# The first expert step of a routed feed-forward layer in two halves, with earlier row addresses and one scatter less

### Which function is being tuned?

```python
logits = jnp.einsum('bsd,de->bse', x, gate_w) + gate_b
probs = jax.nn.softmax(logits, axis=-1)
top_probs, top_idx = jax.lax.top_k(probs, 2)
top_probs = top_probs / jnp.sum(top_probs, axis=-1, keepdims=True)
...
h1 = jnp.einsum('bsd,edh->bseh', x, w1)
h2 = jnp.einsum('bsd,edh->bseh', x, w2)
hidden = jax.nn.silu(h1) * h2
expert_out = jnp.einsum('bseh,eho->bseo', hidden, w3)
return jnp.einsum('bseo,bse->bso', expert_out, dispatch)
```

### What does the change do?

The four tiles of the first step are worked on as two halves of two tiles, in banks of PSUM of their own (`turn_first`, `up_first`, `turn_hidden_first`, `down_first` on TensorE and their counterparts on the other engines), and the order of the second and third step on TensorE and VectorE is laid out anew around it. The streaming matmuls before and within the first step are left out, 54 instead of 50 stand ahead of the stage. Sync engine and ScalarE queue each load two of the four tiles of the first two steps, at addresses computed ahead of the wait for the rows; ScalarE does one small Silu ahead of it as well. The last of the 144 scatters, of a tile that is never filled (at most 143 are), is not issued. `ago` counts one more on the even semaphores, as the first step now raises them twice.

```diff
-            first = sp.value_load(tile_table[0:1, 0:1], min_val=0, max_val=RADIX * RADIX - 1)
+            first = [places(sp.value_load(tile_table[0:1, 2 * q:2 * q + 1], min_val=0, max_val=RADIX * RADIX - 1))
+                     for q in range(2)]
             wait(sp, pads_written, 16 * NE)
             wait(sp, rows_sent, 128 * NG)
...
-                        if isinstance(i, int) and q == 0:
+                        if isinstance(i, int) and q < 2:
                             if v:
                                 continue
-                            packed = first
+                            at = first[q]
...
+            def round_(i, first=0, last=4):
+                for q in range(first, QB):
 
                     wait(pool, *ago(o_ready, i, q, 0))
                     passed_by(pool)
...
+                    scatter(q, range(last if q == QB - 1 else 4))
+
+            for h in range(2):
+                wait(pool, o_ready[0], h + 1)
+                passed_by(pool)
+                scatter(0, (2 * h, 2 * h + 1))
+            round_(0, first=1)
+            with pool.Fori(1, NQ // QB - 1) as i:
+                round_(i)
+            round_(NQ // QB - 1, last=3)
...
-            keep_streaming(ps_z[:, 0, :], 50)
+            keep_streaming(ps_z[:, 0, :], 54)
...
-                if isinstance(i, int) and i == 0 and q:
+                if isinstance(i, int) and i == 0 and q > 1:
                     keep_streaming(ps_g0[:], 2)
...
-                    keep_streaming(ps_g1[:], 3 if q == 0 else 2)
+                    keep_streaming(ps_g1[:], 2)
...
+            def round_first():
+                experts = {q: experts_of(q) for q in range(2)}
+                turn_first(0)
+                turn_first(1)
+                up_first(0, experts[0])
+                up_first(1, experts[0])
+                turn_hidden_first(0)
+                turn(0, 1)
+                down_first(0, experts[0])
+                turn_hidden_first(1)
+                up(0, 1, experts[1], (0, 1))
+                down_first(1, experts[0])
+                up(0, 1, experts[1], (2, 3))
+                turn(0, 2)
+                turn_hidden(0, 1)
...
-            turn(0, 0)
-            keep_streaming(ps_g1[:], 2)
-            round_(0, first=True)
+            round_first()
...
-            packed = act.value_load(tile_table[0:1, 1:2], min_val=0, max_val=RADIX * RADIX - 1)
+            first = []
+            for q in range(2):
+                packed = act.value_load(tile_table[0:1, 2 * q + 1:2 * q + 2], min_val=0, max_val=RADIX * RADIX - 1)
+                first += [(q, 2 + w, (((packed >> (RADIX_BITS * w)) & (RADIX - 1)) * P).with_bounds(
+                    min_val=0, max_val=NE * REG + (NE - 1) * P)) for w in range(2)]
+            act.activation(rs_c[:, 0, 0:1], eps_col[:], ACT.Silu)
             wait(act, pads_written, 16 * NE)
             wait(act, rows_sent, 128 * NG)
...
+            for q, u, r in first:
+                act.dma_start(x_rows[:, q, u, :], sorted_rows[bass.ds(r, P), :]).then_inc(x_loaded[q], 16)
...
+            def take_first():
+
+                wait(dve, x_loaded[0], 64)
+                for h in range(2):
+                    us = slice(2 * h, 2 * h + 2)
+                    whole, high = x_rows[:, 0, us, 0:D], x_parts[:, 0, us, 0, :]
...
             N = NQ // QB
-            take_rows(0, 0)
+            take_first()
             take_rows(0, 1)
+            hid_first(0)
+            hid_first(1)
+            weigh_first(0)
+            weigh_first(1)
+            take_rows(0, 2)
             round_(0, first=True)
```

More of the change, by code:

```diff
@@ L47, in lm_tower_kernel @@
     assert NE * (REG // P + 1) <= RADIX and REG % P == 0
-    assert S == P and NQ <= HALF and D == HALF and H * DH == 2 * P and NG * GB == NB and NQ % QB == 0 and NE == 16 and NB * D <= NE * 2 * HID
+    assert S == P and NQ <= HALF and D == HALF and H * DH == 2 * P and NG * GB == NB and NQ % QB == 0 and TOPK * NTOK % P == 0 and NE == 16 and NB * D <= NE * 2 * HID
     with ExitStack() as ctx:
@@ L303, in ago @@
         def ago(s, i, q, d):
-            return s[(q - d) % 2], i * (QB // 2) + (q - d) // 2 + 1
+            n = i * (QB // 2) + (q - d) // 2 + 1
+            if (q - d) % 2 == 0 and (not isinstance(n, int) or n > 0):
+                n = n + 1
+            return s[(q - d) % 2], n
         def row(ap):
@@ L393, in _, with places @@
             wait(sp, table_ready, 1)
-            first = sp.value_load(tile_table[0:1, 0:1], min_val=0, max_val=RADIX * RADIX - 1)
+            def places(packed):
+                return [(((packed >> (RADIX_BITS * w)) & (RADIX - 1)) * P).with_bounds(
+                    min_val=0, max_val=NE * REG + (NE - 1) * P) for w in range(2)]
+            first = [places(sp.value_load(tile_table[0:1, 2 * q:2 * q + 1], min_val=0, max_val=RADIX * RADIX - 1))
+                     for q in range(2)]
             wait(sp, pads_written, 16 * NE)
@@ L403, in load_rows @@
                     for v in range(2):
-                        if isinstance(i, int) and q == 0:
+                        if isinstance(i, int) and q < 2:
                             if v:
                                 continue
-                            packed = first
+                            at = first[q]
                         else:
[L410 to L414, removed]
+                            at = places(sp.value_load(tile_table[0:1, bass.ds(i * (2 * QB) + 2 * q + v, 1)],
+                                                      min_val=0, max_val=RADIX * RADIX - 1))
+                        for w, r in enumerate(at):
                             sp.dma_start(x_rows[:, q, 2 * v + w, :], sorted_rows[bass.ds(r, P), :])\
@@ L423, in _ @@
             for q in range(QB):
-                wait(sp, rows_out[q], 64 * (NQ // QB))
+                wait(sp, rows_out[q], 64 * (NQ // QB) - 16 * (q == QB - 1))
             for c, at in enumerate(CHUNKS):
@@ L629, in _, with scatter @@
             send(NG - 1, 0, 8)
-            with pool.Fori(0, NQ // QB) as i:
-                for q in range(QB):
+            def scatter(q, us):
+                for u in us:
+                    pool.indirect_dma_start(
+                        expert_out,
+                        bass.IndirectOffsetOnAxis(ap=ends[:, q, u, 1:2].bitcast(U32), axis=0),
+                        y_rows[:, q, u, :], None).then_inc(rows_out[q], 16)
+            def round_(i, first=0, last=4):
+                for q in range(first, QB):
                     wait(pool, *ago(o_ready, i, q, 0))
                     passed_by(pool)
[L636 to L640, removed]
+                    scatter(q, range(last if q == QB - 1 else 4))
[7 more added lines that the diff above has]
+            round_(NQ // QB - 1, last=3)
         @block.tensor
@@ L1056, in turn @@
                 passed_by(pe)
-                if isinstance(i, int) and i == 0 and q:
+                if isinstance(i, int) and i == 0 and q > 1:
                     keep_streaming(ps_g0[:], 2)
-                wait(pe, x_split, 2 * (i * QB + q) + 2)
+                wait(pe, x_split, 2 * (i * QB + q) + 4)
                 passed_by(pe)
@@ L1095, in down @@
                 wait(pe, *ago(o_ready, i, q, 2))
+                if isinstance(i, int) and i == 0 and q == 1:
+                    wait(pe, o_ready[0], 2)
                 passed_by(pe)
@@ L1104, in at, with at_next @@
                 return (i, q) if q >= 0 else (i - 1, q + QB)
-            def round_(i, first=False, last=False):
-                experts = {-1: experts_of(i * QB - 1)} if not first else {}
-                for q in range(QB):
[L1109 to L1115, removed]
+            def at_next(i, q):
+                return (i, q + 1) if q + 1 < QB else (i + 1, 0)
@@ new lines, in turn_first, with up_first @@
+            def turn_first(h):
+                wait(pe, x_split, 2 * h + 2)
+                for j in range(2):
+                    last = pe.transpose(ps_g[h][:, j * P:(j + 1) * P],
+                                        x_parts[:, 0, 2 * h + j, :, :].rearrange("p i f -> p (i f)"), ident[:])
+                last.then_inc(xt_psum[0], 1)
+            def up_first(h, experts):
+                wait(pe, xt_ready[0], h + 1)
+                for j in range(2):
+                    for part in (ew12_high, ew12):
+                        last = mm(ps_scores[:, h, j * 2 * HID:(j + 1) * 2 * HID],
+                                  x_t[:, 0, 2 * h + j, :].bitcast(F32R),
+                                  part[:, bass.ds(experts[2 * h + j] * (2 * HID), 2 * HID)].bitcast(F32R),
+                                  start=(j == 0 and part is ew12_high))
+                last.then_inc(up_psum[0], 1)
@@ new lines, in turn_hidden_first, with down_first @@
+            def turn_hidden_first(h):
+                wait(pe, xt_ready[0], h + 1)
+                wait(pe, hid_ready[0], h + 1)
+                for j in range(2):
```

(90 more changed lines are left out.)

### Where does the old version spend its time?

One profiled execution on the slowest core, in us unless ns is written; L12 is line 12 of the kernel. 1 busy time (PEld: TensorE's weight loads), 2 busy tenths in 40 slices (PEclk: granted clock), 3 DMA queues, 4 the chain that ended last, 5 costly groups with the idle time before them and its releaser, 6 DMA issues.

```text
span 677.4 us, 15578 instructions
## 1 busy us (share of the span) xinstructions
PE 571.1 (84%) x3943; PEld 443.8 (66%) x3944; DVE 411.4 (61%) x1133; ACT 353.9 (52%) x851; POOL 377.7 (56%) x484
## 2 busy tenths in 40 slices
PE   3879999999999999999999998887987888889700
PEld 2557877777777777777777776535666676668500
DVE  4665887877877887787787787623433334333205
ACT  1346876786686686686676685303433334332300
POOL 6621244744744754654664545451777777777750
PEclk9969999999999999999999999997999979795955
DMA  3940110210210210220120000022252222220028
GB/s 76 188 77 1 32 47 11 56 45 10 55 47 8 55 49 7 55 51 13 46 59 12 16 25 23 21 54 46 59 178 60 58 60 57 57 49 28 26 74 317
DMA packets 74755, 37.43 MB, mean 55 GB/s; under 512 B 54054, under 2 KB 66726, under 8 KB 74598
## 3 DMA queue, kind: packets, MB, share of 16 engines
q1 hardware_dynamic: 63382, 25.44, 16.8%
q0 software_dynamic: 8704, 9.06, 4.1%
q10 hardware_dynamic: 2640, 2.58, 1.2%
HBM read 22.73 MB, written 14.32 MB: 55 GB/s over the span
## 4 chain that ended last, share of the span: by engine, by line
PE 64%; DVE 16%; issue 9%; ACT 5%; DMA 3%; POOL 2%; DVEq 1%; SPq 0%; ACTq 0%; POOLq 0%
PE bank L647 22%; PE ps_z L647 17%; PE ps_scores L647 10%; PE bank L828 3%; PE bank L1090 3%; PE bank L1062 3%; PE bank L863 2%; PE bank L718 2%; ACT probs_t L1274 2%; DMA ew_high<-expert_out 1%; ACT g_sb L1242 1%; POOL expert_out L637 1%; PE bank L695 1%; DVE parts_t L1625 1%; DVE lg L1757 1%
## 5 line engine op out<-in xcount | busy, mean ns | idle before, releaser
L637 POOL DMA_INDIRECT expert_out<-y_rows,ends x144 | 139.8, 971 | 61.8 <-issue 40.4
L593 POOL DMA_INDIRECT sorted_rows<-rows,slot_u x120 | 120.2, 1002 | 47.5 <-issue 38.1
L457 POOL TENSOR_TENSOR weighted<-rel_sb,adj_f 128x512 f32<-128x512 f32 x16 | 24.1, 1506 | 90.9 <-PE bank L695 90.7
L647 PE MATMUL ps_z<-v_odd,probs_t 128*128 128x66 f32 x496 | 60.8, 275 | 0.0
L647 PEld LDWEIGHTS ps_z<-v_odd,probs_t 128*128 128x128 f32 x496 | 58.7, 191 | 0.6
L1274 ACT ACTIVATE probs_t<-bank 128x512 f32<-128x512 f32 x64 | 38.1, 597 | 30.2 <-PE bank L828 28.1
L1436 ACT ACTIVATE x_t<-bank 128x512 fp32r<-128x512 f32 x36 | 21.5, 597 | 59.3 <-PE bank L1062 59.3
L1257 ACT ACTIVATE v_odd<-bank 64x128 f32<-64x128 f32 x128 | 35.2, 275 | 26.3 <-PE bank L647 25.1
L647 PE MATMUL bank<-ew_sb,probs 128*128 x288 | 45.4, 307 | 1.3 <-ACT probs L1442 0.9
L1653 DVE TENSOR_REDUCE row_max<-ps_scores 128x16 f32<-128x1024 f32 x32 | 39.0, 1218 | 12.0 <-PE ps_scores L647 12.0
L1957 DVE TENSOR_TENSOR g_sb<-probs_t,ps_scores 128x512 f32<-128x512 f32 x18 | 12.4, 688 | 54.9 <-ACT probs_t L1449 54.9
(11 more groups left out here) (274 smaller groups left out, 1497.8 us busy)
## 6 DMA issues: line engine op xcount, KB each, us to landing
pads<-sorted_rows SPq DMA_DIRECT2D x142, 33.0 KB
rel_sb<-_fside_BSS_rel_dist_dram SPq DMA_DIRECT2D x32, 128.0 KB
ids_sb<-in_x_dram SPq DMA_DIRECT2D x16, 200.0 KB
expert_out<-y_rows,ends POOLq DMA_INDIRECT x144, 2.2
ew<-in_L_ffn_w_dram SPq DMA_DIRECT2D x4, 512.0 KB, 9.9
out_dram<-resid SPq DMA_DIRECT2D x32, 64.0 KB
resid<-out_dram ACTq DMA_DIRECT2D x1, 2048.0 KB
sorted_rows<-rows,slot_u POOLq DMA_INDIRECT x120
```

Of the source, the lines that this page charges most:

```text
L593: pool.indirect_dma_start(sorted_rows, bass.IndirectOffsetOnAxis(ap=at[:, k, b:b + 1], axis=0), src[:, k, b, :], None).then_inc(rows_sent, 16)
L637: pool.indirect_dma_start(expert_out, bass.IndirectOffsetOnAxis(ap=ends[:, q, u, 1:2].bitcast(U32), axis=0), y_rows[:, q, u, :], None).the ...
L647: return pe.matmul(out, lhsT, rhs, start=start, stop=stop, skip_group_check=True)
```

### How long did it take before?

| | before |
|---|---|
| time, median of 3 runs | 678.57 us (678.03 to 678.68) |
| profiled execution: its time, its span | 679.21 us, 677.4 us |
| PE busy | 571.1 us (84%) |
| DVE busy | 411.4 us (61%) |
| ACT busy | 353.9 us (52%) |
| POOL busy | 377.7 us (56%) |
| scatters into `expert_out` | 144, 971 ns each in the mean |
| mean granted TensorE clock | 0.937 |

### What did the forecast say?

The prediction took GpSimd's scatters to set the end, with one lasting hole before the second step's rows. One scatter less (1.26 us) plus those rows sooner (3.6 us) made 4.9 us, giving 673.7 us, range 671.3 to 676.3.

### Faster or slower?

The kernel needs nearly the same time, 0.38% less.

The changed kernel takes 676.06 us (median of 11 runs, 674.43 to 678.18), beside 678.68 us (677.94 to 681.22) for the kernel before in the same number of runs. The ratio is 0.9962, with a 95% interval of 0.9947 to 0.9977: faster by 2.6 us, between 1.6 and 3.6. The profiled execution took 677.46 us, with a span of 675.7 us.

What follows compares the result with a forecast made beforehand.

Steps and rivals of the forecast that it cites:

- One scatter less takes off 1.26 us: On GpSimd, each scatter takes 0.96 us plus 0.30 us of issue, so issuing one fewer ends the kernel 1.26 us sooner.
- Rows land 0.5 us sooner by addresses ready beforehand: At the first step's row loads, addresses computed ahead were to land the rows perhaps 0.5 us earlier.
- The first scatter comes over 4 us sooner: On GpSimd, the first step's scatters were to start near 466 us instead of 470.25, over 4 us sooner.
- 6.5 had been estimated: In the first step, about 6.5 us until the first half is weighted, instead of 10.3, with the split at 0.5 us.
- The second step's rows come 3.6 us sooner, behind a hole of about 2 us: Before GpSimd's second-step scatters: rows ready near 472.8 us instead of 476.44, 3.6 us sooner, with about 2 us of waiting.
- After that TensorE needs about as long for a step as before, so that gain stays: After the second step, TensorE needs a little less than four scatters per step, so the 3.6 us are kept.
- The term of 3.6 us in the sum: The second step's rows at 472.8 us instead of 476.44, counted as 3.6 us of the 4.9 us total gain.
- The clock as the uncertainty: TensorE's granted clock, 0.58 between 458 and 462 us and 1.00 later, could stay low longer and delay the second step.
- the extra 1.5 us of a high clock: If the shorter gap kept TensorE's clock high around the first step, another 1.5 us would be won.

### Why was the prediction right in direction and too large in size?

The measured time, 676.06 us, lies only just inside the range of 671.3 to 676.3 us; the forecast of 673.7 us took 4.9 us off, and 2.6 came. The main cause of the measured outcome: the scatters are released by TensorE's steps, and in the profiled executions TensorE is only 1.1 us ahead at the sixth of the 36 expert steps; that lead and one scatter period of 1.26 us are the gain. The last scatter came 2.21 us sooner. Below, a wait "beyond issue" is GpSimd's idle time before a scatter less the 0.30 us that lie between any two.

- **One scatter less takes off 1.26 us: right.** The kernel before with the last scatter alone left out was 1.7 us faster (0.5 to 2.9), an interval that holds 2.6 us too, and in the trace each scatter still takes 0.96 us and 0.30 us of issue.
- **Rows land 0.5 us sooner by addresses ready beforehand: wrong.** They landed 6.89 us after the last routed send, 6.87 before. Only the second step's rows were at hand sooner: their split began 8.03 us after that send instead of 10.34.
- **The first scatter comes over 4 us sooner: right,** 4.09 us, in part because two misses cancelled: the rows came no sooner, but from their split to the end of the first half's weighting it took 6.20 us, where 6.5 had been estimated. In the trace this start is worth nothing by itself: when GpSimd was made to start 2.74 us later, the last scatter came 0.06 us later. The time was then 0.9979 of the kernel before against 0.9962 for the change, with overlapping intervals, so by the times alone it could have cost from nothing to most of the delay.
- **The second step's rows come 3.6 us sooner, behind a hole of about 2 us: nearly right,** 3.00 us and 2.24 us beyond issue.
- **After that TensorE needs about as long for a step as before, so that gain stays: here it failed.** The term of 3.6 us in the sum, the second step's earlier rows, was down to 1.1 us at the sixth step. TensorE's pace was much as before, but the 3.00 us were not its own lead: the second step's rows are early because their down product was pulled ahead by half an up product, and the third step's followed 6.16 us later instead of 4.84. TensorE's own lead was 1.69 us, and 1.09 at the sixth step, where its clock was low in the profiled execution of after and not in that of before. GpSimd therefore waits again before the third step (0.99 us beyond issue) and the sixth (1.17 us). That the kernel before had no slack there stood in its trace: its sixth step already waited 0.16 us beyond issue (497.01 us), so that the wait before the second step was not the only one, and the scatters could come sooner from there on only by about as much as TensorE did.
- **The clock as the uncertainty: right in kind.** It was 0.59 between 462 and 466 us, where it had been 0.57 before, so the extra 1.5 us of a high clock were not won, and it fell to 0.50 at the sixth step in the profiled execution.

The cross-check was made from both sides. TensorE's delay by 12 streaming matmuls (2.6 us) ended the last scatter 4.13 us later and took the whole gain, 1.0014 of the kernel before. Half the up matmuls left out of the second to sixth step brought 0.9925, 2.5 us more than the change. What the times leave open is the rearrangement's own share: with all 144 scatters it was 0.7 us faster than the kernel before, with an interval from 1.9 us faster to 0.5 us slower, so that the missing scatter could by the times be all of the gain. Traces put its share at the last scatter at 0.3 us (all 144 scatters, against the kernel before), 0.95 us (the change against the kernel before, less one period) and 1.56 us (the change against the kernel before with one scatter left out). No run separates the halves from the new order of the second and third step or from the streaming matmuls left out.

The Trainium skill, Perfetto Trace Analysis, section DMA Instruction — SWDGE (GPSIMD), says that the profiler's end of such an instruction is when its descriptors are written, not when the data has moved. This case's traces agree in that the data lands later: the last scatter's row ends at 653.44 us in the kernel after, and the chain of waits has the sync engine released by its transfer at 654.61. The next scatter does not wait for that: scatters start 1.26 us apart, 0.96 us of the engine's time and 0.30 us of issue.

### What carries over to other kernels?

When a consumer runs back to back behind a producer, an earlier start of the consumer is kept only as far as the producer is ahead at the tightest later step; look in the trace before for every step at which the consumer waits or nearly waits, not only for the first. Reordering that makes one item early by pushing another behind it moves a hole, it does not close it. Delaying each side by about the same amount helps to tell which of them sets the end, where the change itself moves the time by less than half a per cent; the traces of the delayed kernels are needed with it, as the late start of the consumer alone moved the time by less than the intervals can tell.

### What did the runs show of the hardware?

TensorE works the first and the last of the six rounds from code written out and the four between in a hardware loop. At the entry of the loop it idled 1.34 us in the kernel before and 1.41 in the changed one. That is no cost of the entry alone: at the three turns of the loop that follow it idled 1.77 to 1.92 us in these two kernels, and 1.29 and 1.33 us where it left the loop. With the second round written out as well, the place of the old entry still showed 0.88 us, and the new entry, six steps later, 1.61 us, where the changed kernel has a turn of its loop. That turn, and the clock behind it:

```profile
521.67 0.38 PE L667 MATMUL ps_scores<-ew_high,x_t 128*128 x1 [1.92 <-issue]
```

```profile
524.00:530.00 6.00, 5.84 (x27) 5.44 (x28) 1.82 (x5) 1.76 (x4) 4.48 (x6) 0.50 0.25 57
```

What fills these idle times no run shows. At 38 of the 39 entries, turns and exits of the eight traces the granted clock then fell from 1.00 to 0.50, that is from 2.4 to 1.2 GHz, at the latest about three us after work had begun again; at the old entry with the round written out it stayed at 1.00. The exception is the entry in the profiled execution of the kernel before, where the clock stayed at 1.00 through 1.34 us of idling. The Trainium skill, TensorE: Matmul & The Clock Gate, section What's actually happening, says that the low clock is the default and activity lifts it; the traces agree in that the fall follows the idling, and the exception shows that an idle time of this length does not always bring it.
